# DLRM tower in float32: another order of the first transfers, dense rows padded to 128, and other places for the last top layers

**Profile.** The page is one execution under the profiler, slowest core; times in us unless marked ns, Lnnn a source line. Parts: engine busy times, 40 slices in busy tenths (PEclk is TensorE's granted clock), DMA queues, the critical chain, the costliest instruction groups (busy, mean ns, idle before and its releaser), DMA issues.

```text
span 1210.5 us, 12510 instructions
## 1 busy us (share of the span) xinstructions
PE 1169.2 (97%) x4100; PEld 770.5 (64%) x4100; DVE 1119.0 (92%) x976; ACT 688.2 (57%) x782; POOL 997.6 (82%) x612
## 2 busy tenths in 40 slices
PE   1889999999999999999999999999999999999997
PEld 0456666666667666666666666666666666666665
DVE  2589999999998999999998999999999899999975
ACT  1456555666564666565566565566555456556553
POOL 6678889989887889888897888899888698985553
PEclk9999999999999999999999999999999999999998
DMA  5888767767765767767675666676676577676220
GB/s 183 322 327 301 261 238 281 289 232 264 285 217 211 281 229 275 286 237 250 241 296 211 252 249 242 248 296 247 248 282 244 178 298 257 239 282 260 103 104 1
DMA packets 84881, 295.02 MB, mean 244 GB/s; under 512 B 12607, under 2 KB 22591, under 8 KB 59600
## 3 DMA queue, kind: packets, MB, share of 16 engines
q1 hardware_dynamic: 74576, 291.58, 63.9%
q0 software_dynamic: 10240, 2.64, 2.0%
HBM read 291.55 MB, written 52.24 MB: 284 GB/s over the span
## 4 chain that ended last, share of the span: by engine, by line
PE 94%; DVE 2%; DMA 2%; POOL 1%; issue 1%; ACT 1%; SPq 0%; DVEq 0%
PE z_ps L407 22%; PE z_ps L414 18%; PE z_ps L428 18%; PE z_ps L416 16%; PE z_ps L390 16%; PE spare_ps L458 1%; DMA x_rows<-x0c 1%; PE passing_ps L503 1%; DVE kept L550 1%; POOL gathered L349 1%; PE spare_ps L448 1%; PE spare_ps L449 1%; DVE low L560 0%; DVE passing_ps L550 0%; PE spare_ps L467 0%
## 5 line engine op out<-in xcount | busy, mean ns | idle before, releaser
L360 POOL TENSOR_TENSOR low<-kept,high 128x1024 fp32r<-128x1024 f32 x288 | 689.0, 2406 | 124.1 <-ACT high L656 89.8
L550 DVE TENSOR_TENSOR kept<-x_rows,z_ps 128x1024 f32<-128x1024 f32 x448 | 529.5, 1211 | 25.0 <-ACT z_ps L659 20.8
L656 ACT ACTIVATE high<-kept 128x1024 fp32r<-128x1024 f32 x288 | 305.2, 1060 | 238.2 <-DVE kept L550 226.3
L414 PE MATMUL z_ps<-high,w_high 128*128 128x512 f32 x960 | 387.9, 409 | 1.0 <-ACT high L656 0.8
L349 POOL DMA_INDIRECT gathered<-in_table,index_sb x320 | 308.4, 964 | 75.0 <-issue 61.9
L416 PE MATMUL z_ps<-high,w_low 128*128 128x512 f32 x896 | 351.0, 392 | 0.0
L428 PE MATMUL z_ps<-low,w_high 128*128 128x512 f32 x960 | 338.3, 445 | 0.0
L407 PE MATMUL z_ps<-kept,w_whole 128*128 128x512 f32 x640 | 303.7, 597 | 5.9 <-DVE kept L550 5.9
L560 DVE TENSOR_TENSOR low<-passing_ps,high 128x1024 fp32r<-128x1024 f32 x192 | 233.7, 1217 | 14.1 <-PE z_ps L428 14.0
L428 PEld LDWEIGHTS z_ps<-low,w_high 128*128 128x128 f32 x960 | 180.8, 188 | 90.7 <-issue 48.1
L550 DVE TENSOR_TENSOR passing_ps<-x_rows,z_ps 128x1024 f32<-128x1024 f32 x192 | 234.4, 1221 | 0.7 <-DMA x_rows<-x0c 0.6
(11 more groups left out here) (25 smaller groups left out, 164.1 us busy)
## 6 DMA issues: line engine op xcount, KB each, us to landing
x_rows<-x0c SPq DMA_DIRECT2D x160, 1024.0 KB, 5.3
right_sb<-x0t SPq DMA_DIRECT2D x31, 1792.0 KB
x0c<-x0t SPq DMA_DIRECT2D x64, 512.0 KB, 7.8
x0c<-x0t SPq DMA_DIRECT2D x64, 128.0 KB, 7.5
left_sb<-x0t SPq DMA_DIRECT2D x96, 80.0 KB
x0t<-x0t SPq DMA_DIRECT2D x32, 234.0 KB, 2.9
gathered<-in_table,index_sb POOLq DMA_INDIRECT x320, 3.3
x0t<-gathered SPq DMA_DIRECT2D x32, 80.0 KB, 2.8
```

The lines of the kernel that those rows point to most:

```text
L360: nc.gpsimd.tensor_tensor(low_of(k, la, j), product_of(k, la, j), high_of(k, la, j).bitcast(f32), ALU.subtract).then_inc(s_low_gpsimd[la], 1)
L414: last = nc.tensor.matmul(z, w_high[la][:, 2 * i + n, :], moving, start=(j == 0 and n == 0), stop=False)
L550: nc.vector.tensor_tensor(product_of(k, la, j), rows, xk, ALU.mult).then_inc(s_prod[la], 1)
L656: nc.scalar.activation(high_of(k, la, j), product_of(k, la, j), ACT.Copy).then_inc(s_high[la], 1)
```

**Old kernel.**

| | before |
|---|---|
| time, median of 3 runs | 1214.4 us (1212.03 to 1214.7) |
| time of the profiled execution | 1212.26 us |
| its span | 1210.5 us |
| TensorE, VectorE busy | 1169.2 us (97%), 1119.0 us (92%) |
| ScalarE, GpSimd busy | 688.2 us (57%), 997.6 us (82%) |
| chain of work that ended last | TensorE 94%, VectorE 2%, DMA 2% |
| highest rate of DMA in a fortieth of the span | 327 GB/s |
| VectorE's one long wait for `x_rows` | 4.1 us |
| one spread (1024 KB), issue to landing | median 5.3 us, longest 16.0 us |

**Task.**

```python
x0 = e                                   # (1024, 39, 16)
for idx, (W, b) in enumerate(params):    # W0 (39,39,128), W1 and W2 (39,64,128)
    z = relu(einsum('bhd,bkd,hks->bsd', x0, xk, W) + b[None, :, None])
    if idx != 2:
        xk = z[:, :64, :]; direct.append(z[:, 64:, :])
    else:
        direct.append(z)
z = concatenate(direct, axis=1).sum(axis=-1)          # (1024, 256)
h = concatenate([z, dense_ctx], axis=1)               # dense_ctx (1024, 16)
h = relu(h @ W_top1 + b_top1)                         # 272 -> 512
h = relu(h @ W_top2 + b_top2)                         # 512 -> 256
y = h @ W_top3
```

**Patch.**

- Tile 0: its rows and their three repeats are stored straight from SBUF (three stores instead of a store and a repeat in DRAM). Its right side comes in four pieces instead of two, the copies of quad 0 go between them, and the rest of the copies behind them. Quad 0 is spread before tile 1's rows are stored, quad 1 before they are repeated.
- Later tiles: the store, the repeat, the sides and the copies of tile k+2 go between the five spreads of tile k+1, no longer ahead of them. The top layers' weights are loaded in tile 1 and not before tile 0.
- GpSimd issues 24 gathers ahead instead of 30, and the others 6 slots later.
- The dense inputs and their weights lie in buffers of 128 partitions, which VectorE clears at the start; their contraction runs over 128 rows. The bias of the first top layer is added there, and its relu is one instruction a round.
- ScalarE takes tile 0's left side ahead of the dense results.
- The last batch's first top layer (64 columns) runs in one round of four blocks instead of two rounds of two.
- Batch four's second top layer runs between the layers 1 and 2 of tile 31, its third behind step 1 of layer 2.

```diff
-PAIR_PIECES = (0, 4)
 PIECES = [(0, 4), (4, SPREAD)]
+FIRST_PIECES = [(0, 1), (1, 3), (3, 5), (5, SPREAD)]
...
-AHEAD = 3
+FIRST_GATHERS = 24
...
+def parts(b):
+    return 1 if HID1 // 128 * batch_columns(b) <= COLS else 2
+
+
+def parts_done(b):
+    return sum(parts(c) for c in range(b))
+
+
+LATE = batches_ending(LAST, 1)
...
-        dense_sb = hidden1[0:DENSE, :, :].rearrange("p m n -> p (m n)")
-        top1_dense_sb = hidden2[0:DENSE, :, :].rearrange("p m n -> p (m n)")
+        dense_sb = hidden1[:, :, :].rearrange("p m n -> p (m n)")
+        top1_dense_sb = hidden2[:, :, :].rearrange("p m n -> p (m n)")
...
+        def store_first(queue):
+
+            queue.wait_ge(s_gathered[0], 16 * GATHERS)
+            whole, rest = divmod(FIELDS * SAMPLES, GATHERS)
+            piece, turn = GATHERS * DIM, FIELDS * COLS
+            rows = gathered[:, 0, :, :].rearrange("p g d -> p (g d)")
+            flat = rows_of(0, 0, SCRATCH_ROWS)
+            queue.dma_start(bass.AP(flat.tensor, flat.offset, [[piece, whole], [turn, REPEATS], [1, piece]]),
+                            rows[0:whole, :].unsqueeze(1).broadcast_to([whole, REPEATS, piece])).then_inc(s_first_rows, 16)
+            queue.dma_start(bass.AP(flat.tensor, flat.offset + whole * piece, [[piece, 1], [turn, REPEATS], [1, rest * DIM]]),
+                            rows[whole:whole + 1, 0:rest * DIM].unsqueeze(1).broadcast_to([1, REPEATS, rest * DIM])).then_inc(s_first_rows, 16)
+            queue.dma_start(bass.AP(flat.tensor, flat.offset + REPEATS * turn, [[piece, GATHER], [1, piece]]), rows).then_inc(s_first_rows, 16)
...
+        def copy_quads(queue, k, first, end, a, done):
+
+            half = COPIES // 2
+            mine = x0c[k, first:end, half * a:half * (a + 1), :]
+            start = rows_of(k, field_of(first, a, 0), SCRATCH_ROWS)
+            if first == 0:
+                rows = bass.AP(start.tensor, start.offset, [[0, half], [COLS if a == 0 else TURNED_STEP * COLS, QUAD], [1, COLS]])
+                queue.dma_start(mine[0].rearrange("n (r c) -> n r c", r=QUAD), rows).then_inc(done, 16)
+            else:
+                rows = bass.AP(start.tensor, start.offset, [[0, half], [2 * QUAD * COLS, end - first], [1, QUAD * COLS]])
+                queue.dma_start(mine.rearrange("q n c -> n q c"), rows).then_inc(done, 16)
+
+        def copy_first(queue, first, end, done):
+            for a in range(2):
+                copy_quads(queue, 0, first, end, a, done)
+
+        def copy(queue, k):
+            for a in range(2):
+                copy_quads(queue, k, 0, 1, a, s_copied[k % 4])
+                copy_quads(queue, k, 1, QUADS, a, s_copied[k % 4])
...
         def first_sides(queue):
 
-            queue.wait_ge(s_repeated[0], 16)
+            queue.wait_ge(s_first_rows, 3 * 16)
             load_left(queue, 0, s_first_left)
-            for n, (a, b) in enumerate(PIECES):
+            for n, (a, b) in enumerate(FIRST_PIECES):
+                if n == 2:
+                    copy_first(queue, 0, 1, s_first_copied)
                 load_right(queue, 0, a, b, s_first_right[n])
+            copy_first(queue, 1, QUADS, s_first_rest)
...
+                if k == 0 and q < 2:
+                    sp.wait_ge((s_first_copied, s_first_rest)[q], 2 * 16)
+                elif k > 0 and q == 0:
+                    sp.wait_ge(s_copied[k % 4], 4 * 16 * ((k + 3) // 4))
...
-            sp.dma_start(dense_sb, dense).then_inc(s_dense, 16)
-            sp.dma_start(top1_dense_sb, w_top1[2 * SIZE:, :]).then_inc(s_dense, 16)
...
+            sp.wait_ge(s_cleared, 2)
+            sp.dma_start(dense_sb[0:DENSE, :], dense).then_inc(s_dense, 16)
+            sp.dma_start(top1_dense_sb[0:DENSE, :], w_top1[2 * SIZE:, :]).then_inc(s_dense, 16)
+            store_first(sp)
             first_sides(sp)
-            copy(0)
             sp.wait_ge(s_w0_ready, 1)
+            spread(0, 0)
             store(sp, 1)
-            for q in range(QUADS):
+            spread(0, 1)
+            repeat(sp, 1)
+            for q in range(2, QUADS):
                 spread(0, q)
-            repeat(sp, 1)
             sides(sp, 1)
-            copy(1)
-            sp.dma_start(top1_sb[0:HALF, 0, :], w_top1[HALF:SIZE, :]).then_inc(s_top, 16)
-            sp.dma_start(top1_sb[HALF:SIZE, 0, :], w_top1[0:HALF, :]).then_inc(s_top, 16)
-            sp.dma_start(top1_sb[:, 1, :], w_top1[SIZE:2 * SIZE, :]).then_inc(s_top, 16)
-            sp.dma_start(top2_sb[:, :, :], w_top2.rearrange("(m p) n -> p m n", p=128)).then_inc(s_top, 16)
+            copy(sp, 1)
             for k in range(TILES):
+                spread(k + 1, 0)
                 if k + 2 < TILES:
                     store(sp, k + 2)
+                spread(k + 1, 1)
+                if k + 2 < TILES:
                     repeat(sp, k + 2)
+                spread(k + 1, 2)
+                if k + 2 < TILES:
                     sides(sp, k + 2)
-                    copy(k + 2)
-                for q in range(QUADS):
-                    spread(k + 1, q)
+                spread(k + 1, 3)
+                spread(k + 1, 4)
+                if k + 2 < TILES:
+                    copy(sp, k + 2)
+                if k == 1:
+                    sp.dma_start(top1_sb[0:HALF, 0, :], w_top1[HALF:SIZE, :]).then_inc(s_top, 16)
+                    sp.dma_start(top1_sb[HALF:SIZE, 0, :], w_top1[0:HALF, :]).then_inc(s_top, 16)
+                    sp.dma_start(top1_sb[:, 1, :], w_top1[SIZE:2 * SIZE, :]).then_inc(s_top, 16)
+                    sp.dma_start(top2_sb[:, :, :], w_top2.rearrange("(m p) n -> p m n", p=128)).then_inc(s_top, 16)
...
             pool.wait_ge(s_index, 1)
-            for k in range(AHEAD):
-                for g in range(GATHERS):
-                    gather(k, g)
+            done = FIRST_GATHERS
+            for n in range(FIRST_GATHERS):
+                gather(n)
             for k in range(TILES):
-                g = 0
                 for la in (1, 2):
                     for j in of_kind(la, "P"):
                         subtract(k, la, j)
                         for _ in range(GATHERS_BEHIND[la].get(j, 0)):
-                            gather(k + AHEAD, g)
-                            g += 1
+                            gather(done)
+                            done += 1
...
-                    elif step == 2:
+                    elif step == 2 and b not in LATE:
                         mlp2(b)
-                    elif step == 3:
+                    elif step == 3 and b not in LATE:
...
+                late_top(k, mlp2)
                 for j in range(PAIRS):
                     first(k, 2, j)
+                    if j == 1:
+                        late_top(k, mlp3)
...
-            pe.wait_ge(s_repeated[0], 16)
+            pe.wait_ge(s_first_rows, 3 * 16)
             contract_dense(0, DENSE_PARTS)
             pe.wait_ge(s_w0_ready, 1)
             contract0(0)
...
-            mlp1(b, 0)
-            mlp1(b, 1)
+            for part in range(parts(b)):
+                mlp1(b, part)
...
+            nc.vector.memset(dense_sb, 0.0).then_inc(s_cleared, 1)
+            nc.vector.memset(top1_dense_sb, 0.0).then_inc(s_cleared, 1)
...
-                    nc.scalar.activation(dense_part[:, m, COLS * n:COLS * (n + 1)], dense_bank(i), ACT.Copy).then_inc(s_dense_taken, 1)
-
-            def mlp_relu1(b, half):
-
-                n = columns_of(b)
-                act.wait_ge(s_added, HALVES * b + half + 1)
-                for i in range(2):
-                    m = 2 * half + i
-                    relu(hidden1[:, m, 0:n], spare_ps[:, 0, 256 * i:256 * i + n], bias_top1_sb[:, m:m + 1], s_h1r)
+                    nc.scalar.activation(dense_part[:, m, COLS * n:COLS * (n + 1)], dense_bank(i), ACT.Identity,
+                                         bias=bias_top1_sb[:, m:m + 1]).then_inc(s_dense_taken, 1)
+
+            def mlp_relu1(b, part):
+
+                act.wait_ge(s_added, parts_done(b) + part + 1)
+                nc.scalar.activation(hidden1[:, hidden_slots(b, part), 0:batch_columns(b)], hidden_z(b), ACT.Relu).then_inc(s_h1r, 1)
...
+                late_top(k, mlp_relu2)
                 for j in range(PAIRS):
                     round_high(k, 2, j)
+                    if j == 4:
+                        late_top(k, mlp_out)
...
+            act.wait_ge(s_columns, 16)
+            take_left(0)
             take_dense(0, DENSE_PARTS)
-            take_left(0)
-            act.wait_ge(s_columns, 16)
```

More of the change, by code:

```diff
@@ L52 @@
 BATCH_MAX = max(b - a for a, b in BATCHES) * SAMPLES
-HALVES = HID1 // 256
 DENSE_PARTS = HID1 // 128
+LAST = TILES - 1
 def field_of(quad, half, i):
@@ L90, in batches_ending, with batch_columns @@
     return [b for b, (_, end) in enumerate(BATCHES[:-1]) if end == (k if la == 2 else k - 1)]
+def batch_columns(b):
+    return (BATCHES[b][1] - BATCHES[b][0]) * SAMPLES
+def parts(b):
[3 more added lines that the diff above has]
+LATE = batches_ending(LAST, 1)
 def batch_of(k):
```

(125 more changed lines are left out.)

2 lines of the change are left out of this document (removed).

**Predicted.** The prediction took TensorE to bound the steady state (97% busy, 94% of the chain), with gains only at start and end: 5.5 + 5 + 3 + 1.1 = 14.6, say 15 us, giving 1199.5 us, between 1194 and 1206.

**Effect.** The kernel now needs 2.4% more time.

The changed kernel takes 1242.1 us (median; 1239.25 to 1247.86) against 1213.9 before: ratio 1.0238, 95% interval 1.0221 to 1.0256. It is slower by 28 us, where 15 us less had been forecast.

A forecast was written before the change was run, and what follows sets the result against it.

The forecast's parts named there:

- The price that the prediction put on lateness: In every tile, spreads sharing layer 2: half a microsecond late in each of 31 tiles eats the gain.
- the dense contraction starts 1.5 us earlier: Start: the repeats no longer follow the store, so the dense contraction should begin about 1.5 us before 24.70.
- layer 0 at the full clock, 6 us instead of 9.11, and 6 us earlier: Tile 0: layer 0 starts near 29.5 instead of 35.59; 128 rows raise the clock, 14 instructions take 6 us, not 9.11.
- 5.5 us won by layer 2 of tile 0, and 5 more since tile 1's spreads go ahead: Start: 5.5 us gained when tile 0's layer 2 begins; 5 us more as tile 1's spreads precede tile 2's sides and copies.
- 3 us at the end for batch four's later top layers, and 1.1 us for the last batch's first top layer in one round: End: second top layer moves into the pause, with the third 3 us; the last batch's second round goes, 1.1 us.
- The strongest way to a slower kernel: Every tile: spreads share layer 2 with 3.5 MB of the tile behind; a whole microsecond late gives 1230 us; slower 0.03.

**Why the prediction was wrong.**

**The main cause: the new order of the transfers in the loop, 34 to 39 us.** The prediction held it unlikely that the spreads come late in the loop, since the 9.2 MB of a tile are 28 us at 327 GB/s and fit in a period of 36, and so its sum had no term for late spreads in the loop. That was the step that failed.

It compared a sum of bytes with a whole period, where a deadline counts. Between the issue of the first of a tile's five spreads and VectorE's use of the fourth there are 20.5 us. In that time the changed kernel puts a store (80 KB, landed after 4.96 us), a repeat (landed after another 4.77), 2 MB of sides and four spreads of 1 MB (the fifth goes out right behind them) through one queue, and the queue stands still for the two landings. That takes 22.2 us. For the fourth quad alone: VectorE had done with its buffer at 627.07 and wanted it full at 639.64, 12.6 us later, but its spread was issued only at 631.04, behind the sides, and took 10.28 us, where the median of a spread was 5.3 in the kernel before. The trace of the kernel before had shown the queue standing like this: tile 2's store was issued at 60.35 and its repeat, which waits for that landing, at 69.09. The DMA engines are near full in that stretch and far from it behind it; the table of windows of the changed kernel shows both (us, busy of TensorE, weight loads, VectorE, ScalarE and GpSimd, granted clock, DMA share, GB/s):

```profile
619.20:629.50 10.30, 10.30 (x35) 6.39 (x34) 10.30 (x10) 9.29 (x10) 9.04 (x6) 1.00 0.85 314
629.50:641.30 11.80, 11.80 (x48) 8.85 (x48) 10.10 (x9) 5.94 (x6) 11.47 (x7) 1.00 0.94 340
641.30:655.50 14.20, 13.13 (x42) 7.55 (x41) 14.16 (x13) 5.62 (x7) 10.49 (x9) 1.00 0.34 128
```

An average over the period (some 250 GB/s) hides a first part at 85 to 94% and a rest at 34%.

The price that the prediction put on lateness was right in kind: half a microsecond in each tile was to cost half a microsecond each. In a tile without MLP work VectorE does 20 products and 6 subtractions at about 1.13 us a start, two layer-0 products together 3.9 and two sums 1.2: some 34.5 of the period's 34.8 us. So VectorE has no slack in which a wait of 0.6 to 3.5 us could vanish. The waits for spread rows went from 4.7 to 44.1 us.

The runs show it from both sides. The kernel before with nothing but the new loop order took 1248.9 us, 34 us more than 1215.3 for the kernel before on that chip. The changed kernel with the old loop order (and 30 gathers issued ahead instead of 24) took 1202.8 us, 39 us less than 1242.1. The waits agree: 44.1 us in the changed kernel, 4.0 with the old order. The fewer gathers aren't the cause: the kernel before with the new loop order has 30 of them and the loss, and the changed kernel with its sides moved behind the spreads has 24 and no loss.

**What in the order it is: two halves that only together miss the deadline.** With the 2 MB of sides moved behind the last spread and the landings still waited for, 1201.7 us. With the sides left where they are and tile k+3's store and repeat issued at the end of the turn before, so that nothing has to land between the spreads, 1203.5 us (with 30 gathers ahead; their 0.3 MB leave that stretch too). The overrun is only 1.7 us of 22, and either change removes more: the second has the sides issued 6.3 instead of 10.3 us behind the first spread. Putting everything of the next tile behind all spreads isn't the cure: 1255.1 us, as the sides then come too late (VectorE waited 56.2 us for the left side's copy that hangs on them). The new order serves tile k+2 where the old one had reached tile k+3; it has a tile less of lead, and within what is left two deadlines stand, the fourth quad and the right side.

The Trainium skill, "DMA: Bandwidth & Descriptors", section "Queues, rings and completion order", says that on each DMA engine descriptors are consumed in ring order, and section "Anatomy of one DMA — SWDGE (gpsimd) path" that "any semaphore wait happens on the issuing sequencer before dispatch". The traces agree with both: the 80 KB store took 4.96 us to land behind a 1 MB spread, where it took 2.6 us in the kernel before with no spread issued in the 2.8 us ahead of it (lines below), and the last two spreads were issued, not only landed, behind both landings.

```profile
618.13 0.35 SPq L232 DMA_DIRECT2D x0t<-gathered  x1
620.77 0.58 SPq L240 DMA_DIRECT2D x0t<-x0t  x1
```

**Step: the dense contraction starts 1.5 us earlier.** Wrong; at 25.86 instead of 24.70. The three stores straight from SBUF were issued from 19.36 to 21.6 and had landed only at 25.75; the store and repeat that they replace took from 19.96 to 24.57.

**Step: layer 0 at the full clock, 6 us instead of 9.11, and 6 us earlier.** Near in size: 12 of its 14 instructions took 5.82 us and the other two 1.02. That the clock made the difference is read from the durations alone; the granted clock of the stretch shows as 1.00 in the kernel before too, where the first 4 instructions took 3.75 us. It began at 32.33, 3.3 us earlier than before and not 6, since the dense contraction ahead of it began late; that took 6.63 us (7.17 before).

**Step: 5.5 us won by layer 2 of tile 0, and 5 more since tile 1's spreads go ahead.** The sum was too high: tile 2's layer-0 product starts 5.7 us earlier in the changed kernel (95.7 instead of 101.5), where 10.5 had been put. The first product of tile 0 comes 5.3 us earlier (41.68 instead of 46.98, where 9 to 10 us had been put), and most of this is given back by tile 1, whose layer-0 product starts at 61.05 instead of 62.58. In the changed kernel with its sides behind the last spread it starts at 62.8, and DMA has a share of 1.00 from 36 to 62 us; that the transfers take the gain back is a reading of this and was not tested. The 5 us more were put on the wait at tile 1's first spread, which was there before (4.1 us, ended at 85.84), while the 11.66 us of the chain are those of the second spread; with the old loop order that wait is still 2.1 us. What both terms won together by tile 2 is 4.4 us with the old order of the loop, and 5.0 with the sides behind the spreads.

**Step: 3 us at the end for batch four's later top layers, and 1.1 us for the last batch's first top layer in one round.** Right. From the last low product's contraction to the end it is 12.7 us before and 11.5 after; from tile 31's layer-0 product to that point 64.1 and 60.3. That is 1.2 and 3.8 us, and with both pieces put back as they were before, in the changed kernel with its sides behind the spreads, it took 1206.7 us instead of 1201.7. Batch four's second top layer took 2.77 us in the pause, and the four instructions behind it 1.95 instead of 3.37 us.

**The strongest way to a slower kernel** had been named: half a microsecond to one a tile, 1230 us for the latter, from the spreads sharing layer 2 with the transfers of the tile behind. The place was right and the size was 1.4 us a tile (44.1 us of waits over 31 tiles). The mechanism was half right, as sharing the bytes alone left only 2.1 us of such waits behind tile 0: the landings that the queue waits for between the spreads were not in it. It was given a chance of 3% by the argument that failed.

**What to carry to other kernels.**

Check a queue by deadlines and not by its mean rate: for every transfer, from the moment when its buffer comes free to the moment when its reader wants it, count all that the same queue issues in between, the landings that it stands still for included. An order that takes a tile of lead away has to be read at both ends: here all five spreads and then all of the next tile's transfers took 1202.8 us with one more tile of lead and 1255.1 with one less. And before a busy share of 92% is taken for slack, add up one period: here it was 34.5 of 34.8 us. A change of several parts can hide a gain as well: some 11 us of gain lay under some 39 us of loss.

**What the runs showed of the hardware.**

- A small store behind a large transfer of the same queue lands late: 80 KB in 4.96 us right behind a 1 MB spread (changed kernel, store at 619.77), 2.6 us where the last spread had gone out 2.8 us earlier (kernel before, store at 618.13).
- After the dense contraction on 16 rows (44.6 to 48.3) the granted clock of 48.3 to 51.9 was 0.54, so mostly the lower level, 1.2 GHz, and the four instructions there took 3.56 us. After the same contraction on 128 rows (39.3 to 43.0) it was 1.00 from 43 to 46, 2.4 GHz, and the four took 1.95 us. The other kernel with 16 rows took 3.34 us for the four, and the five others with 128 rows 1.95 or 1.96 each. No run changed the rows alone. The changed kernel's clock fell later all the same: after 2.17 us of idling TensorE worked from 50.96, and from 52.5 to 55.3 the granted clock was 0.50.

  The windows, of the kernel before and of the changed one (the number before the DMA share is the granted clock):

```profile
48.30:51.90 3.60, 3.60 (x6) 1.67 (x6) 3.60 (x4) 3.03 (x5) 1.40 (x1) 0.54 1.02 419
```

```profile
43.00:46.00 3.00, 2.78 (x7) 1.16 (x7) 2.93 (x3) 2.69 (x4) 0.80 (x1) 1.00 0.96 331
```

- In the pause of tile 31 TensorE had been idle for 2.77 us before, with a granted clock of 0.75 from 1178.3 to 1184.4; with the top layer's 2.77 us of work there it stayed at 1.00.
- The Trainium skill, "TensorE: Matmul & The Clock Gate", section "What's actually happening", says that "the default state is throttled, and activity releases the throttle". The two pairs above agree with it. In the first of them TensorE was busy throughout, with the 16-row matmuls, before the clock fell.
